# Last pass: ScalarE empties PSUM into the output buffer, and VectorE subtracts once from SBUF

### What is the reference?

```python
center = jnp.einsum('nchw,oc->nohw', feature, w_center)
step = jax.nn.relu(jnp.einsum('nchw,oc->nohw', feature, w_step))
prob = jax.nn.sigmoid(jnp.einsum('nchw,oc->nohw', feature, w_prob))
offset = jnp.transpose(center * step, (0, 2, 3, 1)) * STRIDE
th = jnp.minimum(jnp.round(gh[None] + offset[..., 0]), h - 1)
tw = jnp.minimum(jnp.round(gw[None] + offset[..., 1]), w - 1)
tgt = jnp.mod((th * w + tw).reshape(n, h * w).astype(jnp.int32), h * w)
sample = jax.vmap(lambda idx: grid_flat.at[idx].set(grid_flat))(tgt).reshape(n, h, w, 2)
...
sampled = _grid_sample_bilinear(feature, ngrid)
proped = sampled * prob + feature * (1.0 - prob)
return feature * prob + proped * (1.0 - prob)
```

### What does the change do?

A semaphore s_ev counts copies by ScalarE. ScalarE copies each turned part from PSUM into the output buffer: parts 0 and 1 of a tile before its four sigmoid and square steps, parts 2 to 4 behind them. It also takes over the waits for a free output buffer (s_out) and for the earlier uses of the buffers. TensorE's turns wait for these copies. VectorE subtracts x in one operation over the whole tile, from SBUF, once all five copies are made; its two later operations stay.

```diff
--- before.py
+++ after.py
@@ -314,6 +314,7 @@
         s_sg = sem("s_sg")
         s_gq = sem("s_gq")
         s_df = sem("s_df")
+        s_ev = sem("s_ev")
         s_o = sem("s_o")
         s_out = [sem(f"s_out{k}") for k in range(ORING)]
 
@@ -625,7 +626,7 @@
 
                     def turn(j):
                         if not static or g >= 1 or j >= 2:
-                            pe.wait_ge(s_df, g * PARTS + (j - 1))
+                            pe.wait_ge(s_ev, g * PARTS + (j - 1))
                         flat = flat_a[:, (k * PARTS + j) % 2]
                         for r in range(PART):
                             mm = pe.transpose(flat[:, r * P:(r + 1) * P], sampled[:, j * PART + r, :], ident[:, :])
@@ -689,6 +690,15 @@
                     nc.scalar.copy(f1_whole[:, g % FRING, c], banks[slot % SLOTS].rearrange("q h n -> q (h n)")
                                    ).then_inc(s_em, 1)
 
+            def copy_part(g, k, j):
+
+
+                act.wait_ge(s_st, g * PARTS + (j + 1))
+                run = slice(j * PART, (j + 1) * PART)
+                nc.scalar.copy(
+                    o3_slots[k % ORING].rearrange("p (q r) -> p q r", r=RUN)[:, :, run],
+                    flat_a[:, (k * PARTS + j) % 2, 0:PART * P].rearrange("p (r q) -> p q r", r=PART)).then_inc(s_ev, 1)
+
             def store(p, g, t, k):
                 act.wait_ge(s_o, g + 1)
                 act.dma_start(out_v[p, :, bass.ds(t * ROWS, ROWS), :],
@@ -702,6 +712,14 @@
                     if not static or t < TILES:
                         if static and t < 2 and g >= 2:
                             act.wait_ge(s_o, g - 1)
+                        first = static and g == 0
+                        if static and g == ORING - 1:
+                            act.wait_ge(s_keys, PAIRS)
+                        if not static or g >= ORING:
+                            act.wait_ge(s_out[k % ORING], filled(k - ORING, i, ORING))
+                        if not first:
+                            for j in range(2):
+                                copy_part(g, k, j)
                         for j in range(STEPS):
                             act.wait_ge(s_gz, g * STEPS + (j + 1))
                             rows = z_v[:, k % 2, j * HALF:(j + 1) * HALF, :]
@@ -709,6 +727,11 @@
                                                  ACT.Sigmoid).then_inc(s_sg, 1)
                             act.wait_ge(s_sg, g * STEPS + (j + 1))
                             nc.scalar.activation(rows, rows, ACT.Square, bias=mhalf[:, 0:1]).then_inc(s_gq, 1)
+                        if first:
+                            act.wait_ge(s_near, PAIRS * (GROUPS + 1))
+                            act.wait_ge(s_table, (GROUPS + 1) * 16 * PAIRS)
+                        for j in range(0 if first else 2, PARTS):
+                            copy_part(g, k, j)
                 return step
 
             act.wait_ge(s_iota, 1)
@@ -853,7 +876,6 @@
                 if t == 0:
                     set_near_rounds(PAIRS - 1)
                     near_items(PAIRS - 1)
-                    dve.wait_ge(s_table, (GROUPS + 1) * 16 * PAIRS)
 
             kn_all = keys[:, 0, :]
             a0 = keys[:, 1, :]
@@ -1212,19 +1234,10 @@
                     static = i is None
                     f = ring[:, k % XRING, :]
                     o = o3_slots[k % ORING]
-                    by_run = "p (q r) -> p q r"
-                    if not static or g >= ORING:
-                        dve.wait_ge(s_out[k % ORING], filled(k - ORING, i, ORING))
                     dve.wait_ge(s_f[k % XRING], filled(k, i, XRING))
-                    for j in range(PARTS):
-                        dve.wait_ge(s_st, g * PARTS + (j + 1))
-                        run = slice(j * PART, (j + 1) * PART)
-                        nc.vector.tensor_tensor(
-                            o.rearrange(by_run, r=RUN)[:, :, run],
-                            flat_a[:, (k * PARTS + j) % 2, 0:PART * P].rearrange("p (r q) -> p q r", r=PART),
-                            f.rearrange(by_run, r=RUN)[:, :, run],
-                            ALU.subtract).then_inc(s_df, 1)
-                    dve.wait_ge(s_df, (g + 1) * PARTS)
+                    dve.wait_ge(s_ev, (g + 1) * PARTS)
+                    nc.vector.tensor_tensor(o, o, f, ALU.subtract).then_inc(s_df, 1)
+                    dve.wait_ge(s_df, g + 1)
                     dve.wait_ge(s_gq, (g + 1) * STEPS)
 
                     ins = nc.vector.scalar_tensor_tensor(o, zbuf[:, k % 2, :], 0.25, o, ALU.subtract, ALU.mult)
```

### Where does the old version spend its time?

The page is one execution under the profiler, slowest core; times in us unless marked ns, Lnnn a source line. Parts: engine busy times, 40 slices in busy tenths (PEclk is TensorE's granted clock), DMA queues, the critical chain, the costliest instruction groups (busy, mean ns, idle before and its releaser), DMA issues.

```text
span 2272.7 us, 27063 instructions
## 1 busy us (share of the span) xinstructions
PE 1791.6 (79%) x9000; PEld 1074.4 (47%) x9000; DVE 1820.9 (80%) x2834; ACT 1220.9 (54%) x1402; POOL 353.3 (16%) x307
## 2 busy tenths in 40 slices
PE   5889898978589788861488788888878888888886
PEld 3555455544355454430354455544545545445543
DVE  6664665578687763668899989899989999999998
ACT  3656455545356455541265655566555665555564
POOL 0000000012000343510355355520000000000000
PEclk9999999989799899995699999999999999999998
DMA  7989999999699999994599999999999999999996
GB/s 281 391 341 415 392 380 415 410 364 349 230 358 398 358 385 407 405 383 152 189 425 424 425 425 427 425 428 429 430 429 425 429 428 429 429 429 430 429 428 270
DMA packets 170362, 874.74 MB, mean 385 GB/s; under 512 B 23118, under 2 KB 78175, under 8 KB 119057
## 3 DMA queue, kind: packets, MB, share of 16 engines
q1 hardware_dynamic: 146160, 698.89, 76.7%
q10 hardware_dynamic: 14400, 163.85, 16.9%
q0 software_dynamic: 9696, 10.68, 1.5%
HBM read 516.95 MB, written 359.56 MB: 386 GB/s over the span
## 4 chain that ended last, share of the span: by engine, by line
DMA 36%; PE 26%; DVE 26%; issue 9%; SPq 3%; ACT 1%; DVEq 0%; POOL 0%; ACTq 0%; POOLq 0%
DMA fbuf<-sampled_rows 18%; DMA ring<-x 14%; PE ps_a L631 6%; PE ps_b L638 5%; DVE obuf L1230 5%; PE ps_a L602 4%; DVE obuf L1222 4%; PE ps_b L572 3%; PE ps_a L582 3%; DVE first_only L1230 2%; PE ps_b L602 2%; DVE zbuf L755 2%; DVE zbuf L749 2%; DVE first_only L1222 2%; PE ps_b L582 1%
## 5 line engine op out<-in xcount | busy, mean ns | idle before, releaser
L638 PE MATMUL ps_b<-ring,w_gt 128*128 128x400 f32 x1600 | 601.8, 523 | 4.8 <-ACT zbuf L708 4.7
L631 PE MATMUL ps_a<-ident,fbuf 128*128 128x128 f32 x2500 | 378.9, 294 | 285.5 <-DMA fbuf<-sampled_rows 134.1
L708 ACT ACTIVATE zbuf<-ps_b 128x800 f32<-128x800 f32 x400 | 329.1, 823 | 511.2 <-PE ps_b L638 502.5
L631 PEld LDWEIGHTS ps_a<-ident,fbuf 128*128 128x128 f32 x2500 | 287.2, 148 | 410.7 <-DVE obuf L1222 222.2
L638 PEld LDWEIGHTS ps_b<-ring,w_gt 128*128 128x128 f32 x1600 | 302.4, 199 | 252.5 <-ACT zbuf L708 85.8
L711 ACT ACTIVATE zbuf<-zbuf,mhalf 128x800 f32<-128x800 f32 x400 | 385.1, 963 | 13.0
L1222 DVE TENSOR_TENSOR obuf<-ps_a,ring 128x640 f32<-128x640 f32 x335 | 263.5, 819 | 45.0 <-PE ps_a L631 30.6
L689 ACT COPY fbuf<-ps_a 128x1024 f32<-128x1024 f32 x200 | 199.4, 1015 | 132.1 <-PE ps_a L602 132.1
L602 PE MATMUL ps_a<-first_only,mix 128*128 128x512 f32 x532 | 251.8, 606 | 0.0
L1230 DVE SCALAR_TENSOR_TENSOR obuf<-zbuf,obuf 128x3200 f32<-128x3200 f32 x67 | 234.1, 3493 | 6.8
L1233 DVE TENSOR_TENSOR obuf<-ring,obuf 128x3200 f32<-128x3200 f32 x67 | 233.9, 3492 | 2.3
(11 more groups left out here) (188 smaller groups left out, 1704.6 us busy)
## 6 DMA issues: line engine op xcount, KB each, us to landing
ring<-x SPq DMA_DIRECT2D x200, 1600.0 KB, 17.7
fbuf<-sampled_rows SPq DMA_DIRECT2D x100, 1600.0 KB, 24.0
sampled_rows<-fbuf SPq DMA_DIRECT2D x100, 1536.0 KB, 9.4
out<-obuf ACTq DMA_DIRECT2D x67, 1600.0 KB
out<-first_only ACTq DMA_DIRECT2D x33, 1600.0 KB, 11.7
products<-first_only SPq DMA_DIRECT2D x96, 200.0 KB
first_only<-products SPq DMA_DIRECT2D x48, 200.0 KB, 7.4
obuf<-steps SPq DMA_DIRECT2D x24, 303.0 KB, 8.2
```

Of the source, the lines that this page charges most:

```text
L631: mm = pe.transpose(flat[:, r * P:(r + 1) * P], sampled[:, j * PART + r, :], ident[:, :])
L638: mm = pe.matmul(ps_b[:, (j % 2) * 2 + h, 0:W], w_gt[:, :], f[:, j * HALF + h, :], start=True, stop=True)
L708: nc.scalar.activation(rows, ps_b[:, (j % 2) * 2:(j % 2) * 2 + HALF, 0:W], ACT.Sigmoid).then_inc(s_sg, 1)
```

### What were the times without the change?

| what | value |
|---|---|
| time, median of 3 | 2277.0 us (2275.51 to 2280.4) |
| time of the profiled execution | 2274.32 us |
| its span | 2272.7 us |
| TensorE products busy | 1791.6 us (79%) |
| VectorE busy | 1820.9 us (80%) |
| ScalarE busy | 1220.9 us (54%) |
| GpSimd busy | 353.3 us (16%) |
| mean memory rate | 385 GB/s |

### Faster or slower?

Change in run time: +4.6%.

| | before | after |
|---|---|---|
| time, median | 2277.4 us (2275.51 to 2280.4, 4 runs) | 2382.3 us (2380.78 to 2383.18, 4 runs) |
| ratio, 95% interval | 1 | 1.0461 (1.0448 to 1.0473) |
| span of the profiled execution | 2272.7 us | 2381.4 us |
| granted clock of TensorE, 1900 to 2100 us | 0.96 | 0.92 |
| memory rate in that stretch | 429 GB/s | 392 GB/s |

The account below looks back on a forecast made before the run. The TensorE-ScalarE loop was to set the pace at 11.6 us per tile, 15 us over 100 tiles, plus about 3 us at the end and 1 us for the store: 2296 us, range 2265 to 2325.

Parts of the forecast that it names:

- VectorE's saving: VectorE, last pass: five 0.819 us subtractions out, one of 3.49 us in; 10.48 us per tile, 0.6 less.
- The memory queues hide the gain: Last pass: full queues at 429 GB/s allow one 4.92 MB tile per 11.46 us, hiding most of VectorE's 0.6 us.
- The loop between TensorE and ScalarE: Gate product to sigmoid 1.54, sigmoid to last square 6.99, copy 0.69, three turns 2.4: 11.6 us per tile.
- 0.15 us over the present pace: 15 us for 100 tiles: The 11.6 us loop against the present pace per tile, carried over 100 tiles of the last pass.
- The store: Output buffer taken a tile earlier, leaving its store about one tile's time to land; 1 us counted.
- where 3 were forecast: End of the kernel: the last tile's whole subtraction begins only after its last copy; about 3 us more.
- the 690 ns estimated: ScalarE's copy of 640 elements, five per tile, estimated at 0.69 us each from 800 and 1024 elements.

Follow-up runs that it names:

- the first four experiments: Changed kernel with six unused products (1.0784), with halved stores (1.0432), with both (1.0757); kernel before with three unused products (1.0163).

### Why was the prediction wrong?

The forecast was 2296 us, with 2265 to 2325 us as range, and the kernel took 2382.3 us. A slower kernel was forecast as the likeliest outcome, and most of the mechanism held; one term was missing.

**VectorE's saving.** Five subtractions of 0.819 us out, one of 3.49 us in, 10.48 us per tile: right. Three operations of 3.49 us stand in the trace.

**The memory queues hide the gain.** Right as a bound: at 429 GB/s a tile of 4.92 MB takes 11.46 us. In the changed kernel the queues were not the limit, at 373 to 398 GB/s over stretches of 200 and 400 us; a tile at full clock took 11.46 us there even with half of each tile stored and 328 GB/s.

**The loop between TensorE and ScalarE, put at 11.6 us.** Right within 0.2 us for a tile at full clock, which took 11.46 us. The step that failed is the one behind it: this length was taken for all 100 tiles, "0.15 us over the present pace: 15 us for 100 tiles". It had been summed from rows at a granted clock of 1.00, and no term stood for a fallen clock, though the clock fell in 31 of 98 tiles of the kernel before. Those falls cost nothing that shows, because VectorE and the queues set the pace and TensorE made up for them in the next tile. The change put three turns and a gate product of TensorE on the loop that sets the pace. With three of the five copies behind ScalarE's squares, it also made TensorE stand still for 2.38 us once per tile, where the kernel before had waits of up to 1.5 us for VectorE and of up to 2.8 us for loaded rows. In 66 of 98 tiles the granted clock fell, behind that wait in the tiles looked at closely and there to 0.50, and 56 of them took 12.6 to 13.2 us instead of 11.46.

**The main cause, with its number.** TensorE's part of the loop slowed when the clock fell. From the first turn after the wait to the next sigmoid it took 5.45 us instead of 3.77, and the tile 13.14 us instead of 11.46, the same 1.68 us. The tiles between 12.6 and 13.2 us, all with a fallen clock, hold 84.7 us above 11.46 us each. With three unused matrix products (2.1 us) laid into TensorE's wait of 2.38 us, and nothing else altered, the clock stood at 1.00 in 89 of 98 tiles and the kernel took 2309.1 us: 1.0147 of the time before instead of 1.0461, so 3.1% of 4.6% are the clock's. In the kernel before, two such products in its wait of 1.4 us removed all but 4 of the falls and left the time where it was (1.0007, 0.9996 to 1.0018). The Trainium skill says in "TensorE: Matmul & The Clock Gate", in the part on the HAM clock gate, that the slow clock is the default and that sustained activity releases it. The traces agree: unused work alone lifted the clock and shortened the changed kernel.

**The store.** It was seen that the output buffer is taken a tile earlier; 1 us was counted for it. ScalarE waited 34 times for a store, 43.7 us in all, but with half of each tile stored the kernel still took 2369.3 us. The 0.3% between the two is about the noise, and over half of what the tiles gained stands in two shorter pauses of ScalarE (the pauses are told of below), so the store is a small part of the 4.6%.

**What is left, 1.5%.** It stays when the three products hold the clock, and the trace of that run places it; no run changed any of it alone. Its span is 36 us longer than that of the kernel before: 25 us in the 98 tiles, 11 us at the start and the end. Four tiles take 15.6 to 16.1 us, 17.6 us over the usual length. In each, ahead of tiles 24 and 36 of each image pair, ScalarE's loop over twelve tiles starts again and ScalarE stands still for 5.1 to 5.6 us. One transfer of instructions falls into each pause of the changed kernel. The kernel before has no such pause and one such transfer near the same four points in all, and its ScalarE ran five copies fewer per tile. That points to the loading of ScalarE's longer program, but no run tested it. The second image pair starts with a tile of 21.7 us (15.7 before), as ScalarE waits 11.2 us for VectorE to finish the tile ahead, a wait that was 8.7 us before. At the end the three VectorE operations of the last tile begin only after its last copy: 5.5 us more, where 3 were forecast.

**The range.** Its top, 2325 us, left some 0.4 us per tile over the pace. Most tiles with a fallen clock were 1.2 to 1.7 us over it, and two tiles of three had one: such a loop needed a term of its own for the clock.

### What carries over to other kernels?

When work moves so that TensorE's path closes the loop that sets the pace, sum that loop twice, at full clock and with TensorE's part at the lower one, and look in the profile for a wait in which TensorE stands still once per turn. A fall of the clock that costs nothing in the kernel before says nothing about the kernel after. Unused work in such a wait has to fit into it: three products (2.1 us) gave 3.1% back, six (4.2 us) cost another 3.2%. An engine that works in order takes on not only the copies, but also every wait that went with them, and its idle time falls: ScalarE waited about 4.5 us per tile in the kernel before and about 1 us in a tile at full clock after (11.46 less 10.48 us), so a pause of it now shows in the time.

### What did the runs show of the hardware?

- With a wait of 2.38 us once per tile of 11.46 us, the granted clock of TensorE fell in 66 of 98 tiles. With unused products of 2.1 us inside the wait it stood at 1.00 in 89 of 98.
- A float32 product of 128 x 128 by 400 columns stands in the trace as two pieces and took 0.7 us; three of the first four experiments counted one piece for it, and their products came out too long.
- ScalarE's copy of 640 elements from PSUM, written in runs of five, took 763 ns, more than the 690 ns estimated from its copy of 1024 elements (1015 ns) and its sigmoid of 800 (0.84 us). By the table for ScalarE in the Trainium skill, "VectorE: DVE Perf Modes", in the section on the TRN2 errata, a copy of 640 from PSUM is estimated at 812 cycles of 1.2 GHz, 677 ns. The measured 763 ns decides. Whether the runs of five make the difference was not tried.
- In a loop of twelve tiles with five copies more per tile, ScalarE paused for 5.2 to 5.5 us at four restarts of the loop, and one 8 KB transfer of the instruction queue fell into each pause.
